# Local transformer: sine products out of PSUM ahead of the norm, the query norm on the scores, scores on 64-row tiles

### What is the reference?

```python
x = x + full_attention(layernorm(x))          # 16 heads of 8, RMS norm on q and k
x = x + local_transformer(layernorm(x))       # below, six layers
x = x + multi_query_attention(layernorm(x))
x = x + fp4_mlp(x)
# a layer of the local transformer: 1024 tokens, 16 heads of 64, windows of 32
q, k, v = split(shift_tokens(x) @ Wqkv)
q = l2norm(q) * qs;  k = l2norm(k) * ksc
q = q * cos * scale + rotate_half(q) * sin * scale
k = k * cos / scale + rotate_half(k) * sin / scale
sim = where(mask, -max, (q @ k2.T) * 8)       # k2, v2: this window and the one before
x = softmax(sim) @ v2 @ Wo + x
x = ffn(shift_tokens(x)) + x                  # layer norm, gated gelu
```

### What does the change do?

Queries and keys are rotated before they are normed: the cosine product reads the raw copy, the sine product reads the projection in PSUM, chunk by chunk, with its halves swapped by the access pattern. The key rows are normed last, after the rotation, in the step after. The query norm is multiplied into the scores, in PSUM, before the row maxima; the mask's -1e30 is multiplied too and stays large. The rotation buffer and the table of gains are doubled. The key layout loses its zeros: scores are products of 64 rows, with even and odd heads on the two halves of the rows, 32 queries by 64 keys each, and the mask enters by a placing product of 64 rows. Key rows are copied in two pieces instead of four. The order of all bodies is new. In the full attention, three quarters of the first step's score products (those from the eighth on) read padded queries, 128 rows high.

```diff
 # full attention
+    NARROW = 8
+            place_queries(0)
             place_queries(1)
-                q_rows = QX[:, n % 2, j] if n else QS[rows_of(j), qb, g]
-                k_rows = KS[:, kg] if n else KS[rows_of(j), kg]
+                wide = n > 0 or i >= NARROW
+                if i == (0 if n else NARROW):
+                    pe.wait_ge(qx_placed[n % 2], 16 * GRP * (n // 2 + 1))
+                q_rows = QX[:, n % 2, j] if wide else QS[rows_of(j), qb, g]
+                k_rows = KS[:, kg] if wide else KS[rows_of(j), kg]
 # local transformer, TensorE
+                    if c >= 2:
+                        pe.wait_ge(rot_s_ready, 4 * n + c - 1)      # project(c)
-                    pe.wait_ge(ex_ready, max(2 * (m - 1) + f + 1, 0))
-                    pe.matmul(pS[f][:, :], ident_b[:, :], bcast_mid(mask[:, m % NT, :], HP), start=True, stop=False, skip_group_check=True)
-                    for h in range(HP // 2):
+                    pe.wait_ge(ex_ready, 2 * m)
+                    for f in range(2):
+                        rows = slice(f * LD, (f + 1) * LD)
+                        pe.matmul(pS[f][:, :], place[rows, :], bcast_mid(mask[rows, min(m % NT, 1), :], HP),
+                                  start=True, stop=False, skip_group_check=True)
+                    k0 = b * P
+                    for h in range(HP):
                         for w in range(NW):
-                            mm = pe.matmul(pS[f][w * WIN:(w + 1) * WIN, h * P:(h + 1) * P],
-                                           q_t[:, 4 * f + h, w * WIN:(w + 1) * WIN], k_t[:, 4 * f + h, :, k0:k0 + 2 * WIN],
-                                           start=False, stop=True, skip_group_check=True)
+                            for f in range(2):
+                                rows = slice(f * LD, (f + 1) * LD)
+                                mm = pe.matmul(pS[f][w * WIN:(w + 1) * WIN, h * 2 * WIN:(h + 1) * 2 * WIN],
+                                               q_t[rows, h, w * WIN:(w + 1) * WIN],
+                                               k_t[rows, h, k0 + w * WIN:k0 + (w + 2) * WIN],
+                                               start=False, stop=True, skip_group_check=True)
 # ScalarE: keys out of PSUM
-                        for c in range(2):
-                            mm = act.activation(k_t[c * LD:(c + 1) * LD, 4 * f:4 * f + 4, c, WIN + b * P:WIN + (b + 1) * P],
-                                                pT[f][c * LD:(c + 1) * LD, :].rearrange("p (h n) -> p h n", n=P), ACT.Copy)
-                        mm.then_inc(qk_evac, 1)
+                        act.activation(k_t[:, 4 * f:4 * f + 4, WIN + b * P:WIN + (b + 1) * P],
+                                       pT[f][:, :].rearrange("p (h n) -> p h n", n=P), ACT.Copy).then_inc(qk_evac, 1)
 # GpSimd
-                        pool.wait_ge(qn_ready, 2 * n + side + 1)
-                        pool.tensor_tensor(rot_c[:, side], qn[:, side], bcast_mid(tab_g[:, 0, side, :], LH),
+                        pool.wait_ge(proj_read, 6 * n + 2 * side + 2)
+                        pool.tensor_tensor(rot_c[:, side], raw[:, side], bcast_mid(tab_g[:, n % 2, 0, side, :], LH),
                                            ALU.mult).then_inc(rot_c_ready, 1)
 # VectorE
-                        dve.tensor_tensor(qn[:, side], raw[:, side], bcast_last(rn[:, side], LD), ALU.mult).then_inc(qn_ready, 1)
+                        dve.tensor_tensor(k_rows, k_rows, bcast_last(rn[:, m % 2, 1], LD), ALU.mult).then_inc(k_normed, 1)
+                        dve.tensor_tensor(sc, sc, bcast_last(rn[:, m % 2, 0, f::2], 2 * WIN), ALU.mult).then_inc(scaled, 1)
-                    for h in range(2):
-                        tb = tab_g[:, 1, side, 32 * h:32 * h + 32]
-                        mm = dve.tensor_tensor(rot_s[:, side, :, 32 * h:32 * h + 32], qn[:, side, :, 32 - 32 * h:64 - 32 * h],
-                                               bcast_mid(tb, LH), ALU.mult)
-                    mm.then_inc(rot_s_ready, 1)
+                    rows = rot_s[n % 2][:, side, 8 * (c % 2):8 * (c % 2) + 8, :].rearrange("p h (s j) -> p h s j", s=2)
+                    src = pP[c % 2][:, :].rearrange("p (h s j) -> p h s j", s=2, j=LD // 2)
+                    tb = bcast_mid(tab_g[:, n % 2, 1, side, :], HP).rearrange("p h (s j) -> p h s j", s=2)
+                    dve.tensor_tensor(rows, src[:, :, ::-1, :], tb, ALU.mult).then_inc(rot_s_ready, 1)
```

More of the change, by code:

```diff
@@ L413, in place_queries @@
                 sp.wait_ge(stack_read, stacks.index((0, qb, g)) + 1)
-                if n >= 3:
+                if n >= 2:
                     sp.wait_ge(slot_filled, slot_of[("max", n - 2, NM - 1)] + 1)
@@ L1073, in __init__ @@
         W.v_blk = sb("v_blk", [P, NW, HP, P])
-        W.k_t = sb("k_t", [P, HP, 2, WIN + 2 * P])
+        W.k_t = sb("k_t", [P, HP, WIN + 2 * P])
         W.wo_loaded, W.ff_loaded, W.gain_loaded, W.consts_loaded, W.zeros_set = (
@@ L1120, in gpsimd @@
         yield
-        pool.memset(W.k_t[:, :, :, :], 0.0).then_inc(W.zeros_set, 1)
+        pool.memset(W.k_t[:, :, :], 0.0).then_inc(W.zeros_set, 1)
 def local_layers(nc, d, W, XR, XA, XF, ident, ones_mean, center, v_dram):
@@ L1135, in local_layers @@
         stage_loaded, w_hi_ready, w_lo_ready = W.stage_loaded, W.w_hi_ready, W.w_lo_ready
-        tab_g = sb("tab_g", [P, 2, 2, LD])
+        tab_g = sb("tab_g", [P, 2, 2, 2, LD])
         x_hi, x_lo = ([sb(f"{n}{b}", [P, P], F32R) for b in range(2)] for n in ("x_hi", "x_lo"))
         x_hi_ready, x_split = sem("x_hi_r"), sem("x_split")
-        mask = sb("mask", [P, QT, 2 * WIN], BF16)
+        mask = sb("mask", [P, 2, 2 * WIN], BF16)
+        place = sb("place", [P, P], BF16)
         ident_b = sb("ident_b", [P, P], BF16)
@@ L1145, in local_layers @@
         ssg = sb("ssg", [P, 2, LH])
-        rn = sb("rn", [P, 2, LH])
-        rot_s = sb("rot_s", [P, 2, LH, LD])
+        rn = sb("rn", [P, 2, 2, LH])
+        rot_s = (sb("rot_s", [P, 2, LH, LD]), qn)
         q_t = sb("q_t", [P, HP, P])
         ex = sb("ex", [P, LH, 2 * WIN])
-        neg_mx = sb("neg_mx", [P, LH], BF16)
+        neg_mx = sb("neg_mx", [P, 2, HP], BF16)
         dn = sb("dn", [P, LH])
@@ L1175, in local_layers @@
         proj, proj_read = sem("proj"), sem("proj_read")
-        ss_done, guarded, rn_ready, qn_ready, rot_c_ready, rot_s_ready, rot_q_ready, rot_k_ready = (
-            sem(n) for n in ("ss_done", "guarded", "rn_r", "qn_r", "rot_c_r", "rot_s_r", "rot_q_r", "rot_k_r"))
+        ss_done, guarded, rn_ready, k_normed, scaled, rot_c_ready, rot_s_ready, rot_q_ready, rot_k_ready = (
+            sem(n) for n in ("ss_done", "guarded", "rn_r", "k_normed", "scaled", "rot_c_r", "rot_s_r", "rot_q_r", "rot_k_r"))
         qk_t, qk_evac, prev_copied = sem("qk_t"), sem("qk_evac"), sem("prev_copied")
@@ L1245, in body @@
                         if n == 0:
-                            sp.wait_ge(consts_made, 2)
+                            sp.wait_ge(consts_made, 3)
                         else:
@@ L1285, in qk_rows @@
                     m = n - 1
-                    pe.wait_ge(rot_k_ready if side else rot_q_ready, m + 1)
+                    pe.wait_ge(k_normed if side else rot_q_ready, m + 1)
                     for f in range(2):
@@ L1332, in mix, with score @@
                     mm.then_inc(pv_ready, 1)
-                def score(f):
+                def score():
                     if not on(1):
@@ L1421, in body @@
                 shift(1, 2)
+                norm(2)
                 project(1)
-                norm(2)
                 out_project()
@@ L1426, in body @@
                 project(2)
-                project(3)
                 mlp(0)
                 qk_rows(0)
+                mix(0)
+                project(3)
                 norm(0)
-                mix(0)
                 project(4)
@@ L1434, in body @@
                 mlp(1)
+                mix(1)
+                score()
+                mlp(2)
+                project(5)
                 norm(1)
[L1436 to L1440, removed]
                 mixed_rows()
@@ L1493, in copy_queries @@
                         m = n - 1
-                        act.wait_ge(sc_ready, 2 * m)
+                        act.wait_ge(sc_ready, m)
                         copy_rows(q_t, qk_t, 4 * m, qk_evac)
@@ L1522, in exponentials @@
                     act.wait_ge(dn_ready, m)
-                    act.wait_ge(ex_tr, max(2 * (m - 1) + f + 1, 0))
-                    act.activation(ex[:, 8 * f:8 * f + 8, :], pS[f][:, :].rearrange("p (h n) -> p h n", n=2 * WIN),
+                    act.wait_ge(ex_tr, 2 * m)
+                    act.activation(ex[:, f::2, :], pS[f][:, :].rearrange("p (h n) -> p h n", n=2 * WIN),
                                    ACT.Exp).then_inc(ex_ready, 1)
@@ L1559, in gates @@
                                        bias=small[chunk(k)[0] % 2][0:R, 3 + t:4 + t]).then_inc(f_gate, 1)
+                exponentials(1, 2)
                 read_chunk(0)
```

(106 more changed lines are left out.)

31 lines of the change are left out of this document (14 added, 17 removed).

### What does the profiler show before the change?

How to read it: one execution, slowest core, us unless ns; L and a number is a source line. 1 busy time by engine, 2 the same in 40 slices (tenths; PEclk the granted TensorE clock), 3 DMA queues, 4 the chain that set the end, 5 groups by cost and what they waited for, 6 DMA issues and landing times. The chain is left out here.

```text
span 1418.1 us, 32161 instructions; the slowest of 8 cores (1398.5 to 1418.1 us)
## 1 busy us (share of the span) xinstructions
PE 1299.7 (92%) x12187; PEld 868.8 (61%) x12187; DVE 1137.6 (80%) x1838; ACT 922.9 (65%) x1595; POOL 881.8 (62%) x456
## 2 busy tenths in 40 slices
PE   7999999758999999999999999999999997799954
PEld 5433333236777777777777777777777776444432
DVE  4977787079999999999999999999999994266336
ACT  3455566446777777777887787777777774224522
POOL 3223420079998899889988998899988880100011
PEclk7578899869999999999999999999999999569966
DMA  2000000062444445344544464444534332000000
GB/s 64 16 9 9 17 9 2 8 165 76 105 128 102 105 97 123 87 102 97 128 91 105 105 135 95 106 106 98 132 81 90 85 86 53 24 16 10 2 1 8
DMA packets 229224, 102.07 MB, mean 72 GB/s; under 512 B 210720, under 2 KB 214176, under 8 KB 228944
## 3 DMA queue, kind: packets, MB, share of 16 engines
q1 hardware_dynamic: 228880, 99.43, 30.3%
q0 software_dynamic: 192, 0.59, 0.1%
HBM read 71.41 MB, written 25.56 MB: 68 GB/s over the span
## 5 line engine op out<-in xcount | busy, mean ns | idle before, releaser
L1605 POOL TENSOR_TENSOR lt_rn<-lt_ssg,lt_mhalf 128x16 f32<-128x16 f32 x96 | 278.1, 2903 | 34.8 <-DVE lt_ssg L1705 32.2
L694 DVE TENSOR_REDUCE att_row_max<-att_pM 128x1 f32<-128x512 f32 (+1 forms) x352 | 215.2, 661 | 64.0 <-PE att_pM L483 40.6
L1613 POOL TENSOR_TENSOR lw_rot_c<-lw_qn,lt_tab_g 128x1024 f32<-128x1024 f32 x96 | 266.1, 2772 | 0.0
L621 ACT ACTIVATE att_PT<-att_pS 128x1024 f32<-128x1024 f32 (+3 forms) x192 | 166.5, 916 | 101.1 <-PE att_pS L568 63.2
L1723 DVE TENSOR_TENSOR lt_rot_s<-lw_qn,lt_tab_g 128x512 f32<-128x512 f32 x192 | 194.2, 1052 | 3.6
L643 POOL CAST att_shift_parts<-att_shift 16x128 fp32r<-16x128 f32 x12 | 3.4, 280 | 262.0 <-DVE att_shift L704 262.0
L1712 DVE TENSOR_TENSOR lw_qn<-lt_raw,lt_rn 128x1024 f32<-128x1024 f32 x96 | 156.9, 1635 | 0.3 <-POOL lt_rn L1605 0.3
L1271 PE MATMUL lt_pP<-lw_w_hi,lt_x_hi 128*128 128x512 f32 x288 | 146.6, 509 | 10.2 <-DVE lw_w_lo L1670 6.3
L1629 POOL TENSOR_TENSOR lt_rot_s<-lt_rot_s,lw_rot_c 128x1024 f32<-128x1024 f32 x48 | 140.6, 2929 | 7.4 <-DVE lt_rot_s L1723 0.6
L1697 DVE TENSOR_REDUCE lt_ss<-lt_sq 128x8 f32<-128x512 f32 x192 | 128.2, 668 | 10.0 <-ACT lt_sq L1462 8.6
L483 PE MATMUL att_pM<-att_KS,att_QX 128*128 128x512 f32 (+1 forms) x296 | 125.9, 496 | 3.6 <-DVE att_row_max L694 2.8
(11 more groups left out here) (288 smaller groups left out, 2710.0 us busy)
## 6 DMA issues: line engine op xcount, KB each, us to landing
lw_v_blk<-lt_v SPq DMA_DIRECT2D x384, 128.0 KB, 4.1
lt_v<-lt_v_sb SPq DMA_DIRECT2D x48, 512.0 KB, 4.7
lw_stage<-l_wqkv SPq DMA_DIRECT2D x30, 256.0 KB, 2.8
lw_w_o<-l_wo SPq DMA_DIRECT2D x6, 512.0 KB, 4.7
att_QX<-att_QS SPq DMA_DIRECT2D x40, 64.0 KB, 2.0
lw_w<-l_w SPq DMA_DIRECT2D x6, 341.0 KB, 4.8
lw_w<-l_w SPq DMA_DIRECT2D x6, 192.0 KB, 5.4
lw_qn<-l_wqkv SPq DMA_DIRECT2D x4, 256.0 KB, 3.9
```

What stands on the lines that cost most here:

```text
L621: act.activation(PT[:, (2 * i + h) % 4, :, c0:CH], pS[h][:, :, c0:CH], ACT.Exp).then_inc(exps, 1)
L694: dve.tensor_reduce(row_max[:, j * QSLOT + qt, kh:kh + 1], bank[:, 0:width], AX.X, ALU.max).then_inc(slot_read, 1)
L1605: pool.tensor_tensor(rn[:, side], ssg[:, side], mhalf[:, :].to_broadcast([P, LH]), ALU.pow).then_inc(rn_ready, 1)
L1613: pool.tensor_tensor(rot_c[:, side], qn[:, side], bcast_mid(tab_g[:, 0, side, :], LH), ALU.mult).then_inc(rot_c_ready, 1)
```

### How long did it take before?

| | us |
|---|---|
| time, median of 3 (range) | 1408.81 (1408.46 to 1410.3) |
| time of the profiled execution | 1420.11 |
| its span on the slowest core (others from 1398.5) | 1418.1 |
| TensorE matmul busy | 1299.7 (92%) |
| VectorE busy | 1137.6 (80%) |
| ScalarE busy | 922.9 (65%) |
| GpSimd busy | 881.8 (62%) |

### Faster or slower?

Run time went down by 2.9%.

The changed kernel takes 1367.17 us (median, 1366.9 to 1368.88) against 1408.63 us, a ratio of 0.9707 with an interval of 0.9684 to 0.973: 41 us less. The forecast was 1359 us, 1322 to 1400. Some executions run with a lower clock on one die and take some per cent longer; times and ratios here are of the others.

A forecast was written before the change was run, and what follows sets the result against it. VectorE and TensorE were taken to bound the local transformer, then TensorE and GpSimd after the change. Gains of 48 us there and 2 us for the first maxima, off 1408.63 us, gave 1359 us, range 1322 to 1400.

The forecast's parts named there:

- Two engines full at once, so that what either loses counts 48 times: Local transformer: VectorE and TensorE both full in steps of 18.4 and 18.8 us; about 48 steps, two thirds of the span.
- The sum for VectorE, 1.6 to 2.0 us a step: Local transformer: VectorE loses 7.3 us a step, gains 4.1 us of products and a 1.2 to 1.6 us key norm.
- its remark that part of the old time is waiting inside the instruction: VectorE, local transformer: the 1024-column norm takes 1616 ns, a key addition of the same size 1215 ns.
- Scores of about 2 us a step, no loss: TensorE, local transformer: 128 half-width records replace 64 taking 2.2 us; 1.1 us if tiles overlap, 4.3 if not.
- I give the step 1.0 us: Local transformer: each step gets 1.0 us shorter, not 2, as TensorE and GpSimd then bind; 48 us in all.
- TensorE and GpSimd bind once VectorE is relieved: Local transformer: after the change these two engines limit the step, so it gains 1.0 us, not 2.
- The key copies: ScalarE, local transformer: keys are copied in two pieces instead of four; no size given.
- The way to a slower kernel named beforehand: Score records keep 34 ns each: 2.1 us more TensorE a step, half hidden, about 1450 us; chance of slower 0.12.
- 2 us for full-height first maxima: First maxima: full height may lift the clock of 0.50, but VectorE is busy 23.34 of 24 us there: 2 us.

### Why was the prediction right, and which of its steps were not?

The main cause of the 41 us is that VectorE, which set the pace of the local transformer, was busy 1.8 us a step less, of 17.3. Nearly all of this was waiting for GpSimd inside VectorE's own instructions: the norms and sine products out of SBUF took 1616 and 1044 ns in the mean, but 1216 and 693 in the median, 2.2 us a step of waiting. The new scores and key copies are what let the other engines keep up.

- **Two engines full at once, so that what either loses counts 48 times: right for VectorE, wrong for TensorE alone.** With the 64-row scores and the two-piece key copies alone, old norm and order kept, TensorE's busy time in 540 us of the middle fell from 529.5 to 505.6 us, and the kernel took 1420.68 us, a ratio of 1.0055 to the kernel before; VectorE stood at 511 of 540 us as ever. With everything else changed and 128-row scores, keys copied in two pieces (scores of single heads left out), it took 1380.35 us, a ratio of 0.9801: 28 of the 41 us without the new score products. With the four copies back as well, the relief of VectorE was no gain at all (1474.43 us), and without the new order it was not run.
- **The sum for VectorE, 1.6 to 2.0 us a step: right, and its remark that part of the old time is waiting inside the instruction was the larger half of it.** Sine products out of PSUM took 686 ns (683 forecast), score products 693, the key norm 1.21 us. Busy time fell from 510.4/540 of an 18.28 us step to 474.7/540 of one of 17.61 us, 1.8 us.
- **Scores of about 2 us a step, no loss: right in direction, too dear, and one term left out.** They took 1.67 us instead of 2.16. The mask products went from two of 0.39 us one after the other to two side by side in 0.39 us. Only 13 us of the gain hang on both: with 128-row products and short key copies the kernel took 1380.35 us.
- **"I give the step 1.0 us": mis-sized, and near by luck in part.** It was 0.75 us (35 us over 47 steps). No row stands behind the 1.0. TensorE was busy 98% of the middle and the sum took only 0.2 us off its work, so with TensorE binding next, as the prediction says, an estimate from its own rows is about 0.5 us a step. The mask products' 0.4 us, which the sum does not have, are the likely rest; they were not run alone.
- **TensorE and GpSimd bind once VectorE is relieved: failed for GpSimd, half right for TensorE.** GpSimd's busy time fell by 56 us, and it waits 69 of 540 us for VectorE after the change. 0.6 us more TensorE work a step cost 0.24 us on one core and 0.31 as the mean of eight. What binds then is argued from waits, not shown: a chain across engines, key norm on VectorE, transposes on TensorE, key copies on ScalarE, scores on TensorE.
- **The key copies: named, but given no price.** Copying keys in four pieces again, 1.3 us more on ScalarE, made the kernel 1446.07 us, 1.6 us a step, slower than the kernel before, and the most of the parts undone one at a time (79 us). Two things come together in it: TensorE waited 39.8 of 540 us for the keys, against 6.3, and VectorE's split of the next tile, 0.29 us, was caught behind a GpSimd addition in every second step and took 2.35 us.
- **The way to a slower kernel named beforehand did not happen**: score records at 34 ns each. They came at 13 ns. The true danger lay elsewhere: with 128-row scores back, and with them the four copies, the changed kernel took 1474.43 us, 4.0% more than before by the ratio. Neither half of the change is faster by itself; together they are 2.9% faster.
- **2 us for full-height first maxima: not shown in the time.** With the first maxima from 32-row products, as in the kernel before, the changed kernel took 1367.9 us, against 1367.17. In the two traces, one execution each, full height has the first maxima found 2.3 us later in the first attention and brings the second attention's last row maximum 4.7 us closer to the transformer's end. The trace of before has four cores at a clock of 0.81 between 85 and 110 us; with the same 32-row products put back into the changed kernel all eight stood at 1.00 there.

The forecast of 1359 us thus erred by 8 us: 48 us for the local transformer where 35 were measured between its first and last inverse norm, and 2 for the maxima. The other 6 us of the 41 lie outside that stretch; the second attention, with the last steps of the transformer ahead of it, is the larger part by the traces (6.8 us less as the mean of the cores in the profiled executions). Nor was the new order separated from the later norm, which it belongs to.

### What carries over to other kernels?

When two engines are both over 90% busy, take the change apart in thought: relieve one alone and the time may not move, and a part that looks like trimming (two copies instead of four on an engine that is idle a quarter of the time) can decide when a reordering has put its consumer right behind it. Price each link of the chain from one engine to the next, not only the busy sums. And move elementwise work to operands in PSUM where another engine works in SBUF beside it: the gain is the wait inside the instruction, which no column of waits shows. Compare an instruction's mean with its median to find such waits, and do so again after every edit: a shift of a microsecond on one engine can put two instructions back on top of each other.

### What did the runs show of the hardware?

- **A product of two SBUF operands on VectorE and a product or addition on GpSimd exclude each other, and the first one holds.** The same key norm took 1.21 us when it began 0.58 us ahead of GpSimd's cosine product (which then took 2.87 us) and 3.41 us when it began 0.02 us behind it (which then took 2.35 us). The trace shows it as busy time, not as a wait. In the kernel before it is what lifts the mean of the norm to 1616 ns and that of the sine product to 1044 (medians 1216 and 693); out of PSUM the latter took 673 to 693 ns throughout. The Trainium skill, "SBUF — State Buffer", section "Who interferes with whom", says so: a VectorE instruction with two SBUF inputs contends with a GpSimd instruction that reads SBUF, issue order decides who blocks, and one with at most one SBUF input, outside the two-port modes, does not contend. The trace agrees, with those numbers.
- **GpSimd's power does not block in that way.** VectorE's addition of two SBUF operands ran from 813.39 us in 1.22 us, wholly inside a GpSimd power of 2.90 us on 128x16 elements. That power reads SBUF too, so here the measurement differs from the rule of the Trainium skill just named, and the measurement decides: in the kernel before, the 58 norms and additions of two SBUF operands that began inside a power between 560 and 1100 us (core 4) took 1.21 to 1.22 us each.
- **A cast, with one SBUF operand, can be caught too.** With the 128-row scores and the four key copies put back into the changed kernel, the cast of the next tile, 0.21 us in the median, took 2.37 us or more 10 times of 27 and ended 0.08 or 0.09 us after GpSimd's addition. VectorE, then GpSimd, core 2:

```profile
829.08 2.37 DVE L1680 CAST lt_x_hi<-lt_XA 128x128 fp32r<-128x128 f32 x1
```

```profile
829.00 2.37 POOL L1647 TENSOR_TENSOR lw_qn<-lw_qn,lw_rot_c 128x1024 f32<-128x1024 f32 x1
```

- **Eight tiles of 64 rows by 32 columns overlap**: 128 records of 225 ns each took 1.67 us, 13 ns a record, where four tiles of 128 rows took 34 ns for twice the columns. Two mask products on 64 rows took the time of one (core 2, after). The Trainium skill, "TensorEngine Tiling (Array Packing)", section "Key Properties", says that different tiles can load weights and multiply in parallel; the trace agrees.

```profile
820.80 0.39 PE L1357 MATMUL lt_pS<-lt_mask,lt_place 64*128 64x512 bf16 x2
```
